# Two recurrences on one core: sixteen repeated constant products per turn of the loop are left out

**Profile.** The page is one execution under the profiler, slowest core; times in us unless marked ns, Lnnn a source line. Parts: engine busy times, 40 slices in busy tenths (PEclk is TensorE's granted clock), DMA queues, the critical chain, the costliest instruction groups (busy, mean ns, idle before and its releaser), DMA issues. The chain is left out here.

```text
span 35588.0 us, 346039 instructions
## 1 busy us (share of the span) xinstructions
PE 20983.0 (59%) x102224; PEld 12364.4 (35%) x102224; DVE 24800.1 (70%) x31079; ACT 11479.6 (32%) x29480; POOL 2314.2 (7%) x1687
## 2 busy tenths in 40 slices
PE   1013141221313122130899999988888888999999
PEld 0012020211202021120655555533333335565555
DVE  6999898999989899998433333389999983111111
ACT  2242424324242332413622222233333344222222
POOL 0000010100001010000300000000000002000000
PEclk6555565555556555555999999989999999999999
DMA  2242333334233332423311111111111112000000
GB/s 84 97 109 100 112 100 107 104 104 108 101 114 96 109 103 103 109 99 99 105 36 36 35 35 36 36 37 36 36 36 36 36 50 69 23 23 23 23 23 23
DMA packets 1991306, 2449.17 MB, mean 69 GB/s; under 512 B 616272, under 2 KB 1405776, under 8 KB 1990480
## 3 DMA queue, kind: packets, MB, share of 16 engines
q1 hardware_dynamic: 1987984, 2441.01, 23.1%
q10 hardware_dynamic: 2496, 0.01, 0.0%
HBM read 1309.23 MB, written 1131.44 MB: 69 GB/s over the span
## 5 line engine op out<-in xcount | busy, mean ns | idle before, releaser
L1262 PE MATMUL psum<-idle_work 128*128 128x512 bf16 (+2 forms) x26412 | 7387.9, 341 | 0.0
L1281 PE MATMUL psum<-scan_y,rnn_vt 128*128 128x16 f32 x32764 | 6492.7, 274 | 104.9 <-ACT scan_y L1317 104.9
L1281 PEld LDWEIGHTS psum<-scan_y,rnn_vt 128*128 128x128 f32 x32764 | 4992.5, 191 | 4464.8 <-ACT scan_y L1317 3935.8
L1317 ACT ACTIVATE scan_y<-psum 128x16 f32<-128x16 f32 x16384 | 2998.8, 183 | 8600.8 <-PE psum L1281 8271.8
L1188 DVE COPY scan_cols<-psum 128x512 f32<-128x512 f32 x512 | 354.1, 692 | 7380.9 <-PE psum L1238 7380.9
L413 PE MATMUL psum<-ident,q_tile 128*128 128x128 f32 x1024 | 192.8, 351 | 5803.4 <-ACT q_tile L385 5803.4
L895 DVE COPY_PREDICATED places<-mask,places 128x2048 int16<-128x2048 int16 (+11 forms) x1448 | 3081.8, 2160 | 729.0 <-ACT kept L960 639.5
L960 ACT ACTIVATE kept<-places 128x2048 int16<-128x2048 int16 (+11 forms) x1448 | 2471.3, 1714 | 3351.5 <-DVE places L898 3339.1
L564 PE MATMUL psum<-rank_tile,ident 128*128 128x512 f32 x512 | 380.8, 835 | 4532.3 <-ACT rank_tile L535 4532.3
L874 DVE TENSOR_TENSOR keys<-keys 128x2048 f32<-128x2048 f32 (+10 forms) x1432 | 3041.4, 2124 | 0.0
L898 DVE COPY_PREDICATED places<-mask,kept 128x2048 int16<-128x2048 int16 (+11 forms) x1448 | 3032.1, 2143 | 0.3
(11 more groups left out here) (187 smaller groups left out, 30705.2 us busy)
## 6 DMA issues: line engine op xcount, KB each, us to landing
swap_masks<-mask SPq DMA_DIRECT2D x304, 512.0 KB, 2.6
mask<-swap_masks SPq DMA_DIRECT2D x304, 512.0 KB, 3.3
scan_x<-x_mixed SPq DMA_DIRECT2D x512, 256.0 KB
normed_tile<-normed SPq DMA_DIRECT2D x128, 640.0 KB, 6.3
swap_masks<-mask SPq DMA_DIRECT2D x152, 448.0 KB, 2.5
mask<-swap_masks SPq DMA_DIRECT2D x152, 448.0 KB, 3.1
x_tile<-in_x_dram SPq DMA_DIRECT2D x128, 512.0 KB, 5.3
dist_band<-dist_tile SPq DMA_DIRECT2D x128, 512.0 KB, 4.6
```

The source lines that it names most:

```text
L1262: pe.matmul(c.bank[7][:, 0:columns], c.idle_work[:, 0:P], c.idle_work[:, 0:columns], start=True, stop=True)
L1281: pe.matmul(c.bank[u][:, columns(k)], vt, y, start=False, stop=True, skip_group_check=True).then_inc(s["pre_ready"], 1)
L1317: act.activation(c.scan_y[u][:, e], c.bank[u][:, e], ACT.Sigmoid).then_inc(s["y_ready"], 1)
```

**Old kernel.**

| what | value |
|---|---|
| median of 3 runs | 35602.92 us (35591.81 to 35603.67) |
| profiled execution, its own time | 35590.13 us |
| profiled execution, span | 35588.0 us |
| TensorE matmul busy in the span | 20983.0 us (59%) |
| VectorE busy | 24800.1 us (70%) |
| ScalarE busy | 11479.6 us (32%) |
| first scan, first and last sigmoid start | 17534.8 and 23193.3 us |
| second scan, first product to last sigmoid start | 29673.0 and 35581.9 us |
| mean granted TensorE clock, 17540 to 23130 us (first scan) | 1.00 |
| chain that ended last, by line | L1281 (the step's product) 7%, L1262 (constant products) 6% |

**Computes.**

```python
def _L0_ffn_ref(x, W, V, gamma, beta):          # _L1_ffn_ref is the same
    Wx = jnp.einsum('bti,hi->bth', x, W)        # B=16, T=64*128=8192, H=128
    flat = Wx.reshape(B * T, H)
    Wx = ((flat - mean) * rsqrt(var + BN_EPS) * gamma + beta).reshape(B, T, H)
    def step(yt, wx_t):
        yt = jax.nn.sigmoid(wx_t + yt @ V.T)
        return (yt, yt)
    _, ys = jax.lax.scan(step, zeros((B, H)), swapaxes(Wx, 0, 1))
    return swapaxes(ys, 0, 1)
...
x = x + L0_conv(ln_c(x)); t = t + L0_ffn(ln_t(t))
x = x + L1_conv(ln_c(x)); t = t + L1_ffn(ln_t(t))
```

**Change tried.** The branch that issues sixteen products of 512 columns at the first step of every fourth chunk is removed, in both scans. That step now goes to the last branch, like other steps without a piece of preparation: one product of 512 columns and one of 384. The twenty products ahead of a scan's first step stay.

```diff
-WARM_UP, WARM_AGAIN = 20, 16
+WARM_UP = 20
...
                     pe.matmul(c.bank[u][:, columns(k)], vt, y, start=False, stop=True,
                               skip_group_check=True).then_inc(s["pre_ready"], 1)
 
-                    if k == 0 and q == 0 and not first:
-                        for _ in range(WARM_AGAIN):
-                            idle_work(512)
-                    elif k in TURN_OUT_AT and not first:
+                    if k in TURN_OUT_AT and not first:
```

**Forecast.** The prediction took the serial chain of product and sigmoid, 0.67 us per step, to set the end in both scans. From 35603 us it took 185 off in the first scan and added 30 in the second: about 35450 us, range 35390 to 35620.

**Outcome.** The kernel needs nearly the same time, 0.38% less.

| kernel | median us | runs | ratio to before, 95% interval |
|---|---|---|---|
| before | 35605.49 | 6 | |
| after | 35475.48 (35460.95 to 35481.89) | 6 | 0.9962 (0.9949 to 0.9975) |

The change makes the kernel faster by 130 us, 0.4%. The profiled execution after took a span of 35477.0 us, against 35588.0 us before. The first scan, from its first to its last sigmoid start, went from 5658.5 to 5474.3 us (-184.2), the second from 5908.5 to 5951.3 us (+42.8). Between the scans nothing moved (6480.1 and 6479.1 us), and ahead of them this execution took 31.4 us more. The last is scatter and not the change: three later kernels with the whole change in them reached their first sigmoid at 17532.8, 17535.2 and 17535.9 us, as before (17534.8).

What follows compares the result with a forecast made beforehand.

Steps and rivals of the forecast that it cites:

- First step of the prediction: First scan, turn of the loop: ScalarE's wait for TensorE falls from 3.41 to 0.48 us, about 185 us less over 63 turns.
- Second step: First scan: TensorE never stands idle, before or after the change, so its clock stays full.
- The rival, that the stretch hid a late loop turn of TensorE: First scan: TensorE's loop turn is late like ScalarE's, the gain is gone, time stays near 35600 us; no chance of its own.
- Third step: Second scan, turn of the loop: ScalarE's 5.24 us delay stays and hides the stretch; removal gains nothing, TensorE idles about 4.8 us.
- Fourth step: Second scan: more clock falls, cheap while TensorE idles, charged at 0.5 us per turn, about 30 us more.
- The way to slower that the prediction named: Second scan: clock falls every turn and returns late, 5 us per turn, 315 us more, 35735 us; slower by over 0.2%: 0.13.

**Why the prediction was right.**

**The main cause.** The two scans run the same steps, and the stretch of sixteen products was on the critical path in one of them only. In the first scan it lay between two sigmoids: without it ScalarE waits 0.48 us at the turn of the loop in place of 3.41 us, a turn takes 85.5 us and not 88.47 us, and the scan 5474.3 us and not 5658.5 us: 184 us less. In the second scan ScalarE stands idle for over 5 us at each of the 61 jumps back of its loop, with the stretch or without it; sixteen products (3.61 us) end inside that delay, so their removal gains nothing, and TensorE's clock is low for longer: 43 us more in the profiled pair. The sum is -141 us, and 130 us less were measured (interval 89 to 182). With the stretch left out of the first scan alone the kernel took 35389.56 us, 181 us less than the 35570.23 us of the kernel before on the same chip; out of the second alone 35605.39 us, 35 us more.

**First step of the prediction: 2.93 us off each of 63 turns of the first scan, 185 us.** Right in mechanism and size: 184.2 us. The forecast was worked out from two idle times of ScalarE, 3.41 us beside the stretch and 0.48 us at an ordinary step, and it held since ScalarE's sigmoid of step 0 came on time there.

**Second step: in the first scan TensorE never idles and the clock stays full.** Right: 1.00 before and after. The rival, that the stretch hid a late loop turn of TensorE, is out: in the first scan after the change no wait of ScalarE for TensorE is longer than 0.5 us.

**Third step: in the second scan the delay of ScalarE stays and hides the stretch.** Right: 5.23 us after, 5.24 us before at the turns shown, 61 of them both times. TensorE idles 4.64 us at the turn shown and 4.8 us in the mean of the 61, as forecast.

**Fourth step: the clock falls more often, but cheaply, 0.5 us per turn and 30 us in all.** Right in direction and in its reason; the size was a guess and came out as 0.68 us per turn in the profiled pair. The clock fell at 50 of the 61 delays before and at all 61 after, and was at the lower level for 430 us of the scan before and 713 us after. These 283 us more cost only 43 us: before, the falls began 0.4 to 2.8 us behind the late sigmoid, when TensorE was at work again; after, from 3.2 us ahead of it to 0.1 us behind it, so a part of the low stretch lies in TensorE's idle time. Four kernels in their second scans, two with the stretch (5908.5 and 5885.6 us) and two without (5951.3 and 5921.8 us), put it between 13 and 66 us. The way to slower that the prediction named, 5 us per turn above the mean of 92.4, did not come: the mean turn between late sigmoids went from 92.6 to 93.3 us, and the longest is 96.5 us, against 100.4 us before.

**What the clock costs.** With 23 products in place of 16 in the second scan, and none in the first, TensorE's idle time at the turn was under 0.5 us. Against the same kernel with 16 there, the granted clock was 1.00 and not 0.97, and the scan 92 us shorter, with ScalarE's delays all in place. So the kernel before already paid for a stretch that was too short: 16 products left 1.5 to 2.0 us of idle time, and the clock averaged 0.96 over that scan. The page "TensorE: Matmul & The Clock Gate" of the Trainium skill, section "HAM oscillation — how this bites in real kernels", describes this pattern: waits between bursts of matmuls let the clock drop, and the next burst starts slow. The trace after the change agrees: 4.64 us idle, then a pair of products of 0.61 us where 0.40 us is usual. In the kernel before, waits of 1.5 to 2.0 us were already followed by a fall at 50 of 61 turns.

**What the prediction took as given, and was worth more than the change.** It called ScalarE's lateness "waiting for nothing the profile shows". The runs and traces show what it is: at its jump back ScalarE waits for instructions. With a ScalarE loop of two values of `d` the delays went from 61 to 30, one per jump back, and the second scan from 5951.3 to 5713.6 us. With 61 sigmoids of constants ahead of the scan, whose use is to move that loop in ScalarE's program, all 61 delays were gone, the clock was 1.00, the scan took 5474.3 us as the first does, and the kernel, with the change in it, 34969.61 us, ratio 0.9832 (0.9816 to 0.9849) to before: 477 us less in that scan than with the change alone, over three times its 130 us, out of a wait that the change left as it was. The page "Runtime: NRT & Kernel Launch" of the Trainium skill, section "Instruction fetch mechanics", says: "Branching breaks sequential prefetch." According to that section a taken jump whose target is outside the instructions that the engine holds stalls until they are fetched by DMA. The traces agree: with the change, a queue that the profile marks as moving instructions (q14) carries 311 packets of 8 KB in the second scan, three of them inside each of the 61 delays, the last of which ends 0.9 to 1.2 us before ScalarE goes on; with the loop moved it carries 6, and no delay is left. Which places are bad stays open: moved by 195 instructions the first scan's loop had no delay, though by its distance to multiples of 256 instructions it was expected to, and moved by 256 the second's had all of its 61.

**What to carry to other kernels.**

Filling work that is identical in two loops can be on the critical path in one and free in the other: look at the row behind it in each, and see whether the waiting engine was on time. Size filling by the idle time that it has to cover, for a stretch too short still lets TensorE's clock fall (16 products here; 23 gave 92 us), and where nothing is late it is pure cost (184 us). An engine idle with the releaser "issue" once per turn of its own loop is worth a look at the instruction queue in the DMA view, and an experiment of its own with fewer jumps or the loop moved: here that was worth 477 us in the second scan, against the 130 us of the change.

**What the runs showed of the hardware.**

- At the jump back of its loop of 258 instructions ScalarE stood idle for 5.2 to 5.8 us (0.48 us is usual between steps) at every turn in one place of its program, and never in another; 61 added instructions ahead of it ended this, while 256 did not. Other engines' loops were left as they were.
- Such a delay can be told from a DMA queue that carries instructions (q14 here): three packets of 8 KB in each, 311 in the scan, against 6 in the scan without delays.
- Idle times of 1.5 to 2.0 us on TensorE, straight behind 3.61 us of solid work, were followed by a fall of the clock to the lower level at 50 of 61 turns; idle times under 0.5 us, behind 5.12 us of solid work, at none. With 4.6 to 5.2 us no turn escaped.
- The same second scan differed by 23 us between two executions with the stretch and by 30 us between two without it. ScalarE's delays account for 1 and 5 us of that, and the time at the lower clock went along (430 against 358 us, 713 against 635 us). A first scan without idle time on TensorE repeated to 0.2 us (5474.3 to 5474.5 us in six kernels).
